# K of four heads made in the Strassen stage ahead of attention, in a fused transformer layer on eight cores

## The chip, the cores and the metric

The kernel runs on the 8 cores of one Trainium2 chip. Each core computes half of the tokens of one of four sequences; the cores run the same program and exchange nothing. A time is the device time, in microseconds, of the slowest core from start to end. The time given for a kernel is the median of its runs. Engines: PE (TensorE, matmuls; PEld is its weight load), DVE (VectorE), ACT (ScalarE), POOL (GpSimd), SP (SyncE, here a queue of DMAs).

## The reference

For x of 4 sequences, 2048 tokens, width D = 2048, 16 heads of 128, hidden width 5632:

```
x = x + attn(layernorm(x))            # q, k, v = x @ Wq, x @ Wk, x @ Wv
    scores = (q k^T) * tril(ones)     # masked scores become 0, not -inf
    attn   = softmax(scores / sqrt(2048)) @ v @ Wo
x = x + ffn(layernorm(x))
    xq = int8-round(x);  x1, x3 = xq @ w13;  g = relu(x1)^2 * x3
    out = int8-round(rmsnorm(g)) @ w2
```

A masked score is 0 and so adds exp(0) = 1 to the softmax sum and its row of v to the result. The kernel adds these parts apart, as constants and as suffix sums of v.

## The kernel before, in words

A core keeps its sequence's normalized tokens, transposed, in `lnx` (bf16, 16 chunks of 128 features by 2048 tokens). The token blocks are permuted so that the 1024 tokens it answers for come first. Stages, in order on PE:

1. **Transposes and the first projections** (`PRE`): tokens are normalized and transposed; V of heads 0 to 3 is made by plain matmuls, with three tiles of K and Q of head 0.
2. **The Strassen stage** (`v_product`, L861 on): V of heads 4 to 15. A *unit* is 512 tokens by 512 columns of Wv (four heads) over all 2048 features, in 7 products instead of 8. A product is 16 matmuls of a 128x128 stationary operand with 256 moving columns, so a unit is 112. A *group* is the four units of one set of weights: `NVG` = 3 groups, `NSV` = 12 units. DVE makes the weight sums of a group (`v_sum1`, `v_sums67`, `v_sums34`) in the last unit of the group before, and the sums of token quarters (`token_form`) where they can't be reused. ACT copies each finished quarter to `stage` (`clear_v`), and SP writes it to DRAM (`vsp`). POOL adds the fifth and second product (`nsum`) and issues the weight loads. A group's V comes back to `vt` four heads before it is needed.
3. **Attention** (`STEPS`, L903 on): 16 heads of 12 steps. A step is one row block of keys of each parity against w queries: w is 512, 384, 256, 128 in steps 0 to 3, 512 in steps 4 to 8, and 384, 256, 128 in steps 9 to 11. On PE a step k is, in this order: the two score matmuls of step k+1 (L845, L847); some *filler* matmuls; in step 7 (and in step 1 for the head before) two matmuls of softmax sums (L772, L773); and the two value matmuls of step k (L928), which need the exponentials of step k. The filler is the projection of later tiles: a tile ("K", h, b) or ("Q", h, b) is 128 columns of head h for tokens 512b to 512b+511, 16 matmuls of 512 columns (L729). `MAIN[h]` lists the tiles made during head h; a head before has six of them, 96 matmuls, in all but heads 0, 4, 8, 12 (which also have an "S" tile of suffix sums, 56 matmuls of 8 columns, `UNITS` 14) and head 15 (K, K and two pieces of the output projection). `fill_counts` spreads them: 4 in step 11, the rest evenly over steps 0 to 10. For 96 that is 8, 8, 9, 8, 8, 9, 8, 8, 9, 8, 9, 4.
4. **Output projection, layer norm, and the feed-forward part** with its own Strassen products (L1060), then w2 (L1101).

Around a step in attention, each engine has a written order. DVE, in the loop of `vector_program` at its end: the mask of step k+1 (L1496, steps 0 to 3 and 8 to 11 only), then the column sum of step k (L1442 to L1446, steps 4 to 11), and then, step by step, the ends of a head: `head_pv` (L1471), `head_recip` (L1478, four pieces: at steps 8, 10, and at steps 1 and 2 of the next head), `high_low` at step 11 (L1457, L1459), `low` (L1463), `head_out` (L1485, at steps 0 and 3 of the next head). ACT: the exponential of step k (L1197), then the copies of the tiles that end in step k (L1125, L1127). POOL: the other column sums (L588 to L602). Scores go in turn to banks 2, 3 and 6, 7 of PSUM, filler tiles to banks 0 and 1, the value matmuls to 4 and 5.

SP's queue takes the stores of the stage, then the loads of `vt`, then the loads of later stages, in program order, each behind its wait. POOL's queue issues `wqk` for head h+2 after the column sum of step 4 of head h.

Of the kernel before, what the change touches and what calls it, by code (L numbers as in the profile page):

```python
# [7 lines left out]
F32 = mybir.dt.float32  # L8
# [129 lines left out]
NVG, NSV = 3, 12  # L138
# [3 lines left out]
VROWS = [0, 1, 2, 3, 3, 2, 1, 0, 0, 1, 2, 3]  # L142
FRESH = [_n for _n in range(NSV) if _n not in (4, 5, 8, 9)]
# [4 lines left out]
def form_count(m, n):  # L148

    source = {4: 3, 5: 2, 8: 7, 9: 6}.get(n, n)  # L150
    return FORM[(m, source)]
# [22 lines left out]
def build_program():  # L174
# [13 lines left out]
    vsp_d = nc.dram_tensor("vsp", [NVG, 128, NB * 256], F32, kind="ExternalOutput").ap()  # L188

# [53 lines left out]
    vs67 = [place(f"vs67{i}", (180 + 8 * i) * KIB, 2 * 8 * 256, BF16) for i in range(2)]  # L243
# [196 lines left out]
    def v_weights(n):  # L440
        return wv if n // 4 == 1 else wvb
# [28 lines left out]
    def sync_program(sy):  # L470
# [6 lines left out]
        for n in range(NSV):  # L477
            for r, kind in ((1, "T"), (0, "R")):
                b = 4 * VROWS[n] + 2 * r
                sy.wait_ge(a_v, v_cleared(kind, n))  # L480
                sy.dma_start(vsp_d[n // 4][:, b * 256:b * 256 + 512],
                             stage[n % 2][r][:].bitcast(F32)).then_inc(d_vs[n % 2][r], 16)
        for i in range(2):
            for r in range(2):
                sy.wait_ge(d_vs[i][r], 16 * (NSV // 2))
# [50 lines left out]
    def gpsimd_program(g):  # L536
# [67 lines left out]
        for h in range(H):  # L604
# [19 lines left out]
            g.wait_ge(p_pj, last_index("K", h) + 1)  # L624
# [78 lines left out]
    def tensor_program(t):  # L703
        def project(n):
# [125 lines left out]
        def scores(h, k):  # L830
# [19 lines left out]
        def v_product(m, n):  # L850
# [27 lines left out]
            o = v_bank({1: "R", 2: "Q", 3: "P", 4: "Q", 5: "P", 6: "T", 7: "R"}[m], n) * 512  # L878
            for c in range(DC // 2):
# [236 lines left out]
    def scalar_program(s):  # L1116
# [32 lines left out]
        def clear_v(kind, n):  # L1149
# [7 lines left out]
            side = 0 if kind in "RQ" else 256  # L1157
            if n >= 2 and kind in "PQ":
                s.wait_ge(d_vs[n % 2][r], 16 * (n // 2))
            s.activation(stage[n % 2][r][:].rearrange("p (j w) -> p j w", w=512)[:, :, side:side + 256],  # L1160
# [21 lines left out]
        def exponentials(h, k):  # L1182
# [11 lines left out]
                b0 = 2 + 4 * ((K + 1) % 2)  # L1194
# [108 lines left out]
    def vector_program(v):  # L1303
# [34 lines left out]
        def v_sum1(g):  # L1338
            w = as_quarter_pair(v_weights(4 * g))
            v.wait_ge(d_wvg[g], 16)  # L1340
            if g == 0:
                v.wait_ge(a_xh, 14)
            else:
                v.wait_ge(p_v, VM[(1, 4 * g - 1)])
            v.tensor_tensor(as_quarter(vs1[:]), w[:, 0:8, 0:256], w[:, 8:16, 256:512],
                            op=ADD).then_inc(v_vs1, 1)

        def v_sums67(g):
            w = as_quarter_pair(v_weights(4 * g))
# [98 lines left out]
        def high_low(h):  # L1448
# [41 lines left out]
        def mask(K):  # L1490
# [3 lines left out]
            b0 = 2 + 4 * ((K + 1) % 2)  # L1494
# [352 lines left out]
```

## Time and profile before

| | us |
|---|---|
| median of 3 runs | 1698.88 |
| fastest run, and slowest | 1695.17, 1900.34 |
| the profiled execution | 1695.01 |
| its span (slowest core; all: 1688.4 to 1693.4) | 1693.4 |
| PE busy | 1673.4 (99%) |
| DVE busy | 1101.1 (65%) |
| ACT, POOL busy | 540.4 (32%), 507.5 (30%) |

The span runs from the first to the last instruction of core 2; 1.6 us of the execution's time lie around it. A busy PE is modelled time: a 512-column matmul shows as 379 ns, while successive ones start closer than that. So PE's pace is read from how many matmuls a stretch holds, and not from its busy share. The granted TensorE clock was 0.999 to 1.000 of full on every core.

### The profile page before, as it was taken

To read this page: it belongs to the slowest core of one execution; us is meant where nothing else is said; L and a number is where in the kernel's file an instruction comes from. 1 tells how busy PE (TensorE), PEld (TensorE's weight loads), DVE (VectorE), ACT (ScalarE), POOL (GpSimd) and SP (SyncE) were. 2 spreads that over 40 slices of the span, in tenths; PEclk is the share of its full clock that TensorE was granted. 3 is DMA by queue.
4 is the path that set the end of the run, shared out by engine and by line. 5 is a ranking of instruction groups with operands and counts; after the bars stand their busy time and mean duration, and the time that the engine had idled before them with its cause. 6 is when DMAs were issued, how large, how long until landed. Compare 5 with 4: busy or idle time off the path is not lost.

```text
span 1693.4 us, 28072 instructions; the slowest of 8 cores (1688.4 to 1693.4 us)
## 1 busy us (share of the span) xinstructions
PE 1673.4 (99%) x8991; PEld 845.4 (50%) x8991; DVE 1101.1 (65%) x1614; ACT 540.4 (32%) x796; POOL 507.5 (30%) x533
## 2 busy tenths in 40 slices
PE   8999999999999999999999999999999999999999
PEld 4468885444444444444444444444444444444444
DVE  5786645777786867788777676767676579651001
ACT  3532224444444444424324444443434310000000
POOL 2011015656565564620033333333333320000000
PEclk9999999999999999999999999999999999999999
DMA  9761314222333155298454444445444739389121
GB/s 225 253 100 56 83 51 113 43 42 67 51 76 51 26 90 86 63 187 233 140 100 90 85 93 83 92 83 93 82 93 82 137 67 179 115 149 190 60 75 50
DMA packets 43580, 170.87 MB, mean 101 GB/s; under 512 B 16176, under 2 KB 16432, under 8 KB 28464
## 3 DMA queue, kind: packets, MB, share of 16 engines
q0 software_dynamic: 14832, 118.53, 38.2%
q1 hardware_dynamic: 28464, 50.03, 9.2%
q8 instruction: 78, 1.28, 0.3%
q14 instruction: 62, 0.51, 0.1%
q10 hardware_dynamic: 144, 0.52, 0.1%
HBM read 245.65 MB, written 23.07 MB: 159 GB/s over the span
## 4 chain that ended last, share of the span: by engine, by line
PE 91%; DMA 5%; DVE 2%; issue 1%; DVEq 1%; ACT 0%; POOL 0%; ACTq 0%; POOLq 0%
PE PS L1060 26%; PE PS L729 19%; PE PS L1101 18%; PE PS L887 9%; PE PS L958 5%; PE PS L1007 4%; PE PS L928 4%; DMA xin<-xt 2%; PE PS L845 2%; DMA wo<-wo 2%; PE PS L847 2%; DVE bst L1329 1%; PE PS L1029 1%; PE PS L720 1%; DMA slab<-w 1%
## 5 line engine op out<-in xcount | busy, mean ns | idle before, releaser
L729 PE MATMUL PS<-lnx,wqk 128*128 128x512 bf16 x1536 | 361.9, 379 | 0.0
L1101 PE MATMUL PS<-w2s,arena 128*128 128x512 bf16 x1408 | 304.4, 379 | 0.0
L729 PEld LDWEIGHTS PS<-lnx,wqk 128*128 128x128 bf16 x1536 | 148.7, 98 | 163.4
L1101 PEld LDWEIGHTS PS<-w2s,arena 128*128 128x128 bf16 x1408 | 137.8, 98 | 166.3 <-issue 0.6
L1197 ACT ACTIVATE eb<-PS 128x1024 bf16<-128x1024 f32 x192 | 153.8, 809 | 74.4 <-DVE PS L1496 50.3
L651 POOL TENSOR_TENSOR sqacc<-sqacc,sq 128x512 f32<-128x512 f32 x86 | 112.3, 1306 | 170.6 <-ACT sq L1242 161.9
L591 POOL TENSOR_TENSOR csum<-csum,eb 128x512 f32<-128x512 f32 (+3 forms) x112 | 115.9, 1035 | 115.4 <-ACT eb L1197 111.4
L1602 DVE TENSOR_TENSOR arena<-PS,rt 128x512 bf16<-128x512 f32 x88 | 60.8, 691 | 135.7 <-ACT rt L1251 92.8
L1717 DVE SCALAR_TENSOR_TENSOR ot<-PS,cols,ot 128x512 f32<-128x512 f32 x32 | 24.0, 751 | 179.7 <-PE PS L1101 179.7
L1060 PE MATMUL PS<-xs,slab 128*128 128x512 bf16 x608 | 137.4, 379 | 0.0
L1060 PE MATMUL PS<-xqfm,ws 128*128 128x512 bf16 x608 | 137.4, 379 | 0.0
L1060 PE MATMUL PS<-xqfm,slab 128*128 128x512 bf16 x608 | 137.4, 379 | 0.0
L1478 DVE RECIPROCAL rz<-PS 128x256 f32<-128x256 f32 x64 | 112.5, 1758 | 7.6 <-PE PS L773 2.1
L958 PE MATMUL PS<-wo,att 128*128 128x512 bf16 x482 | 104.8, 379 | 2.2 <-DMA wo<-wo 1.4
L666 POOL TENSOR_TENSOR msum<-m5s,msum 128x512 f32<-128x512 f32 x38 | 51.5, 1356 | 166.2 <-ACT msum L1281 166.2
L1496 DVE TENSOR_TENSOR PS<-PS,masks_sb 128x256 f32<-128x256 f32 x128 | 53.9, 421 | 66.3 <-PE PS L847 64.7
L1242 ACT ACTIVATE sq<-arena 128x512 f32<-128x512 bf16 x88 | 55.2, 628 | 126.3 <-DVE arena L1602 126.3
L1060 PEld LDWEIGHTS PS<-xqfm,slab 128*128 128x128 bf16 x608 | 59.4, 98 | 71.9 <-issue 0.4
L1060 PEld LDWEIGHTS PS<-xqfm,ws 128*128 128x128 bf16 x608 | 59.5, 98 | 71.7
L1060 PEld LDWEIGHTS PS<-xs,slab 128*128 128x128 bf16 x608 | 59.5, 98 | 71.7
L928 PE MATMUL PS<-eb,vt 128*128 128x512 bf16 (+3 forms) x384 | 93.7, 326 | 0.7 <-ACT eb L1197 0.7
L1444 DVE TENSOR_TENSOR csum<-csum,eb 128x512 f32<-128x512 f32 x64 | 72.7, 1135 | 24.2 <-ACT eb L1197 19.9
(180 smaller groups left out, 2358.7 us busy)
## 6 DMA issues: line engine op xcount, KB each, us to landing
slab<-w POOLq DMA_DIRECT2D x44, 1024.0 KB, 8.8
w2s<-w POOLq DMA_DIRECT2D x16, 1408.0 KB, 21.3
wqk<-wqk POOLq DMA_DIRECT2D x16, 1024.0 KB, 10.4
xin<-xt POOLq DMA_DIRECT2D x15, 1024.0 KB, 28.7
wo<-wo POOLq DMA_DIRECT2D x4, 2048.0 KB, 16.7
x1s<-xt SPq DMA_DIRECT2D x8, 1024.0 KB, 5.8
x1sp<-x1s SPq DMA_DIRECT2D x8, 1024.0 KB, 4.8
ot<-x1sp SPq DMA_DIRECT2D x32, 256.0 KB, 7.8
```

What stands on the lines that cost most here:

```text
L591: g.tensor_tensor(a, a, e[:, 512:512 + w], op=ADD).then_inc(g_sum2, 1)
L651: g.tensor_tensor(acc, acc, sq[t % 2][:], op=ADD).then_inc(g_acc, 1)
L729: ins = t.matmul(bank(pb), wqk[a % 2][:, w0 + c * 128:w0 + c * 128 + 128], lnx[:, c * T + b * 512:c * T + b * 512 + 512], start=(c == 0), ...
L887: ins = t.matmul(PS[:, o + j * 256:o + j * 256 + 256], rows, weight(c), start=(c == 0 and j == 0 and m in (1, 2, 5)), stop=(c == DC // 2 - ...
L928: ins = t.matmul(PS[:, (4 + half) * 512 + o0:(4 + half) * 512 + o0 + w], vb[:, (x * NQB + i) * 512 + hh * 128:(x * NQB + i) * 512 + hh * 1 ...
L958: ins = t.matmul(bank(wo_bank(n)), att[:, c * TQ + tc * 128:c * TQ + tc * 128 + 128], wo[e][:, c * 512:c * 512 + 512], start=(c == 0), sto ...
L1007: ins = t.matmul(bank(b0 + x), slab[slab_of(fb)][:, x * D + c * 128:x * D + c * 128 + 128], xqfm[:, hf * 8192 + c * 512:hf * 8192 + c * 51 ...
L1060: ins = t.matmul(out, wgt[:, c * 128:c * 128 + 128], act[:, c * 512:c * 512 + 512], start=(c == 0 and m in (1, 2, 5)), stop=(c == DC // 2 ...
L1101: ins = t.matmul(bank(b), arena[:, f * TQ + hf * 512 + j * 128:f * TQ + hf * 512 + j * 128 + 128], w2s[slot][:, (f % 11) * 512:(f % 11) * ...
L1197: s.activation(dst, src, AF.Exp, scale=ISC).then_inc(a_exp, 1)
L1444: v.tensor_tensor(a, a, e[:, 0:hi - lo], op=ADD).then_inc(v_sum, 1)
L1478: ins = v.reciprocal(rz[half][:, piece * 256:piece * 256 + 256], PS[:, (4 + half) * 512 + piece * 256:(4 + half) * 512 + piece * 256 + 256])
```

## The change

Four heads, `KHEADS` = 2, 6, 10, 13, get their K for tokens 512 to 2047 in the Strassen stage. A fourth group of three units (12 to 14, `VROWS` 3, 2, 1) uses the four heads' K weights in place of a group of Wv. There the weights are the stationary operand and 256 tokens the moving one, so the result comes out transposed as `kf` wants it. It is written to `ksp` and loaded into `kf` one head ahead. The tiles ("K", h, 1), ("K", h, 2), ("K", h, 3) of these heads leave the filler, and ("K", h+1, 1) moves from head h+1 to head h, behind its other tiles.

So 12 tiles (192 matmuls of 512 columns) go and 3 units (336 matmuls of 256 columns) come. Heads 1, 2, 3, 5, 6, 7, 9, 10, 11, 13, 14 have 80 filler matmuls instead of 96, and head 12 has 94 units of filler instead of 110; heads 0, 4, 8 and 15 keep theirs. For 80, `fill_counts` gives 6, 7, 7, 7, 7, 7, 7, 7, 7, 7, 7, 4. POOL issues four loads of K weights in its loop at n = 9. The parity of the units and of the buffers `stage`, `vs67` and the score banks is turned with the odd count of units.

```
+KHEADS = [2, 6, 10, 13]
...
+    m = [x for x in m if not (x[0] == "K" and x[1] in KHEADS and x[2] > 0)]
+    if _h - 1 in KHEADS:
+        m.remove(("K", _h, 1))
+    if _h in KHEADS:
+        m.append(("K", _h + 1, 1))
     MAIN.append(m)
...
+def last_weight_tile(h):
+    return max(last_index("Q", h), last_index("K", h))
...
-NVG, NSV = 3, 12
+NVG, NSV = 3, 15
-VROWS = [0, 1, 2, 3, 3, 2, 1, 0, 0, 1, 2, 3]
-FRESH = [_n for _n in range(NSV) if _n not in (4, 5, 8, 9)]
+VROWS = [0, 1, 2, 3, 3, 2, 1, 0, 0, 1, 2, 3, 3, 2, 1]
+FRESH = [_n for _n in range(NSV) if _n not in (4, 5, 8, 9, 12, 13)]
...
+    ksp_d = nc.dram_tensor("ksp", [4, 128, T // 2], F32, kind="ExternalOutput").ap()
...
-    vs67 = [place(f"vs67{i}", (180 + 8 * i) * KIB, 2 * 8 * 256, BF16) for i in range(2)]
+    vs67 = [place(f"vs67{i}", (188 - 8 * i) * KIB, 2 * 8 * 256, BF16) for i in range(2)]
...
     def v_weights(n):
-        return wv if n // 4 == 1 else wvb
+        return wv if n // 4 in (1, 3) else wvb
@@ SP @@
+                if n // 4 == NVG:
+                    heads = ksp_d[2 * r:2 * r + 2].rearrange("h p w -> p h w")
+                    sy.dma_start(heads[:, :, 256 * VROWS[n]:256 * VROWS[n] + 256],
+                                 stage[(n + 1) % 2][r][:].bitcast(F32)...).then_inc(d_vs[(n + 1) % 2][r], 16)
+                    continue
...
         sy.dma_start(vt[1][:].bitcast(F32), vsp_d[0]).then_inc(d_vt[0], 16)
+        def load_k(x):
+            h = KHEADS[x]
+            sy.wait_ge(p_s, (h - 1) * NS)
+            sy.dma_start(kf[h % 2][:].bitcast(F32)[:, 256:1024], ksp_d[x][:, 256:1024]).then_inc(d_kf[x], 16)
+        load_k(0)
         for g in range(2, 4):
             sy.wait_ge(p_pv, 4 * (g - 1) * NS)
             sy.dma_start(vt[g % 2][:].bitcast(F32), vsp_d[g - 1]).then_inc(d_vt[g - 1], 16)
+            load_k(g - 1)
+        load_k(3)
@@ POOL @@
+            if n == 9:
+                g.wait_ge(p_v, VM[(7, 7)])
+                for x, h in enumerate(KHEADS):
+                    g.dma_start(wv[:, x * D:(x + 1) * D], wqk_d[h][:, D:2 * D]).then_inc(d_wvg[3], 16)
...
-            g.wait_ge(p_pj, last_index("K", h) + 1)
+            g.wait_ge(p_pj, last_weight_tile(h) + 1)
@@ PE: filler after the stage, and scores @@
-                    t.wait_ge(a_v, v_cleared("PQ"[pb], NSV - 1))
+                    t.wait_ge(a_v, v_cleared("PQ"[pb], NSV - 2))
...
-            if k == 0:
+            if k == 0 and h in KHEADS:
+                t.wait_ge(d_kf[KHEADS.index(h)], 16)
+                t.wait_ge(a_pj, max(CLEARED[("K", h, 0)], CLEARED[("Q", h, 0)]))
+            elif k == 0:
...
-            elif k == FIRST[4]:
+            elif k == FIRST[4] and h not in KHEADS:
-            b0 = 2 + 4 * ((K + 1) % 2)
+            b0 = 2 + 4 * (K % 2)
@@ v_product @@
+            if n // 4 == NVG:
+                ...
+                for j, head in enumerate((first, second)):
+                    for c in range(DC // 2):
+                        if m in (3, 4):
+                            at = (c + (8 if m == 4 else 0)) * T + b * 128
+                            rows = lnx[:, at:at + 256]
+                        else:
+                            rows = form_of(m, n)[:, c * 256:c * 256 + 256]
+                        ins = t.matmul(PS[:, o + j * 256:o + j * 256 + 256],
+                                       head[:, c * 128:c * 128 + 128], rows, ...)
+                ins.then_inc(p_v, 1)
+                return
@@ DVE, weight sums of the new group; in_heads and k_half are views of wv, two heads by 1024 columns @@
         def v_sum1(g):
-            v.wait_ge(d_wvg[g], 16)
+            v.wait_ge(d_wvg[g], 64 if g == NVG else 16)
...
+            if g == NVG:
+                v.tensor_tensor(in_heads(vs1[:], 1024), k_half(0, 0), k_half(1, 1), op=ADD).then_inc(v_vs1, 1)
+                return
@@ v_sums67 and v_sums34 likewise: two operations each @@
-            if n in (3, 7):
+            if n in (3, 7, 11):
                 v_sums67(n // 4 + 1)
                 v_sums34(n // 4 + 1)
                 v_sum1(n // 4 + 1)
```

## Rows read from the trace of the kernel before

**Rows 1.** The page: span, and busy time of each engine.
```profile
span 1693.4 us, 28072 instructions; the slowest of 8 cores (1688.4 to 1693.4 us)
PE 1673.4 (99%) x8991; PEld 845.4 (50%) x8991; DVE 1101.1 (65%) x1614; ACT 540.4 (32%) x796; POOL 507.5 (30%) x533
```
**Rows 2.** Chain of waits (start us, us, what): Strassen stage, then one K tile.
```profile
111.43 143.23 PE PS L887 x1312
255.09 3.45 PE PS L729 x16
```
**Rows 3.** Windows: head 5, 96 filler matmuls: PE, PEld, DVE, ACT, POOL busy (count), clock, DMA.
```profile
408.64:438.03 29.39, 29.39 (x150) 14.13 (x148) 22.70 (x28) 12.77 (x19) 17.73 (x19) 1.00 0.23 37
```
**Rows 4.** Timeline (start us, us), PE, steps 0 to 2 of head 6.
```profile
437.86 1.89 PE L729 MATMUL PS<-lnx,wqk 128*128 128x512 bf16 x8
439.59 0.59 PE L928 MATMUL PS<-eb,vt 128*128 128x512 bf16 x2
...
444.78 0.38 PE L928 MATMUL PS<-eb,vt 128*128 128x256 bf16 x2
```
**Rows 5.** Timeline, DVE, from step 8 of head 5 to step 2 of head 6.
```profile
429.48 0.43 DVE L1496 TENSOR_TENSOR PS<-PS,masks_sb 128x256 f32<-128x256 f32 x1 [1.60 <-PE PS L847]
430.01 1.54 DVE L1444 TENSOR_TENSOR csum<-csum,eb 128x512 f32<-128x512 f32 x1
...
434.81 0.42 DVE L1446 SCALAR_TENSOR_TENSOR csum<-eb,csum 128x256 f32<-128x256 bf16 x1
435.32 1.76 DVE L1478 RECIPROCAL rz<-PS 128x256 f32<-128x256 f32 x1
437.00 0.41 DVE L1496 TENSOR_TENSOR PS<-PS,masks_sb 128x256 f32<-128x256 f32 x1
...
439.01 0.43 DVE L1496 TENSOR_TENSOR PS<-PS,masks_sb 128x256 f32<-128x256 f32 x1
...
442.59 0.42 DVE L1496 TENSOR_TENSOR PS<-PS,masks_sb 128x256 f32<-128x256 f32 x1
```
**Rows 6.** Timeline, ACT, in the same stretch.
```profile
428.63 1.02 ACT L1197 ACTIVATE eb<-PS 128x1024 bf16<-128x1024 f32 x1
...
437.69 0.60 ACT L1127 ACTIVATE qf<-PS 128x512 bf16<-128x512 f32 x1 [2.27 <-PE PS L729]
438.18 1.02 ACT L1197 ACTIVATE eb<-PS 128x1024 bf16<-128x1024 f32 x1
439.75 0.81 ACT L1197 ACTIVATE eb<-PS 128x768 bf16<-128x768 f32 x1 [0.55 <-DVE PS L1496]
...
443.32 0.60 ACT L1197 ACTIVATE eb<-PS 128x512 bf16<-128x512 f32 x1 [0.50 <-DVE PS L1496]
```
**Rows 7.** Timeline, head 15: exponential ends late, PE waits for it.
```profile
726.91 0.38 ACT L1197 ACTIVATE eb<-PS 128x256 bf16<-128x256 f32 x1 [0.83 <-PE PS L928]
727.44 0.27 PE L928 MATMUL PS<-eb,vt 128*128 128x128 bf16 x2 [0.69 <-ACT eb L1197]
```
**Rows 8.** L1444: all of its instructions (ns, min/median/max); then one in head 8.
```profile
L1444 DVE TENSOR_TENSOR csum<-csum,eb x64: 691/938/2050, 272.8 to 723.7; 128x512 f32<-128x512 f32 x64
...
518.97 0.69 DVE L1444 TENSOR_TENSOR csum<-csum,eb 128x512 f32<-128x512 f32 x1
```
**Rows 9.** Timeline, step 2 of head 8: ACT, then PE.
```profile
502.10 0.60 ACT L1197 ACTIVATE eb<-PS 128x512 bf16<-128x512 f32 x1 [0.50 <-PE PS L847]
...
502.84 0.38 PE L928 MATMUL PS<-eb,vt 128*128 128x256 bf16 x2
```
**Rows 10.** Timeline, last unit of a group: first and last weight sum, unit 8 begins.
```profile
195.04 1.21 DVE L1353 TENSOR_TENSOR vs<-wvb 128x2048 bf16<-128x2048 bf16 x1
...
199.84 2.29 DVE L1345 TENSOR_TENSOR vs<-wvb 128x2048 bf16<-128x2048 bf16 x1
...
205.59 1.91 PE L887 MATMUL PS<-vs,tok 128*128 128x256 bf16 x16
```
**Rows 11.** DMA issues by line: count, KB each, median us to landing.
```profile
wqk<-wqk POOLq DMA_DIRECT2D x16, 1024.0 KB, 10.4
...
vt<-vsp SPq DMA_DIRECT2D x3, 2048.0 KB, 10.8
wvb<-wv POOLq DMA_DIRECT2D x2, 2048.0 KB, 17.8
wv_sb<-wv POOLq DMA_DIRECT2D x4, 512.0 KB, 22.5
```

More of the change, by code:

```diff
@@ L148, in form_count @@
 def form_count(m, n):
-    source = {4: 3, 5: 2, 8: 7, 9: 6}.get(n, n)
+    source = {4: 3, 5: 2, 8: 7, 9: 6, 12: 11, 13: 10}.get(n, n)
     return FORM[(m, source)]
@@ L308, in build_program @@
     d_wv0 = [sem(f"d_wv0{i}") for i in range(4)]
-    d_wvg = [sem(f"d_wvg{i}") for i in range(NVG)]
+    d_wvg = [sem(f"d_wvg{i}") for i in range(NVG + 1)]
     d_vs = [[sem(f"d_vs{i}{r}") for r in range(2)] for i in range(2)]
+    d_kf = [sem(f"d_kf{i}") for i in range(4)]
     d_vt = [sem(f"d_vt{i}") for i in range(NVG)]
@@ L480, in sync_program @@
                 sy.wait_ge(a_v, v_cleared(kind, n))
+                if n // 4 == NVG:
+                    heads = ksp_d[2 * r:2 * r + 2].rearrange("h p w -> p h w")
+                    sy.dma_start(heads[:, :, 256 * VROWS[n]:256 * VROWS[n] + 256],
+                                 stage[(n + 1) % 2][r][:].bitcast(F32).rearrange("p (h w) -> p h w", w=256)
+                                 ).then_inc(d_vs[(n + 1) % 2][r], 16)
+                    continue
                 sy.dma_start(vsp_d[n // 4][:, b * 256:b * 256 + 512],
-                             stage[n % 2][r][:].bitcast(F32)).then_inc(d_vs[n % 2][r], 16)
+                             stage[(n + 1) % 2][r][:].bitcast(F32)).then_inc(d_vs[(n + 1) % 2][r], 16)
         for i in range(2):
             for r in range(2):
-                sy.wait_ge(d_vs[i][r], 16 * (NSV // 2))
+                sy.wait_ge(d_vs[i][r], 16 * (NSV // 2 + i))
         sy.wait_ge(p_v, len(VPROD))
         sy.dma_start(vt[1][:].bitcast(F32), vsp_d[0]).then_inc(d_vt[0], 16)
+        def load_k(x):
[3 more added lines that the diff above has]
+        load_k(0)
         for g in range(2, 4):
@@ L878, in v_product @@
             o = v_bank({1: "R", 2: "Q", 3: "P", 4: "Q", 5: "P", 6: "T", 7: "R"}[m], n) * 512
+            if n // 4 == NVG:
+                first = {2: w[:, 0:1024], 5: w[:, 5120:6144], 3: w[:, 4096:5120], 4: w[:, 1024:2048],
+                         1: vs1[:, 0:1024], 6: vs67[1][:, 0:1024], 7: vs67[1][:, 2048:3072]}[m]
+                second = {2: w[:, 2048:3072], 5: w[:, 7168:8192], 3: w[:, 6144:7168], 4: w[:, 3072:4096],
+                          1: vs1[:, 1024:2048], 6: vs67[1][:, 1024:2048], 7: vs67[1][:, 3072:4096]}[m]
+                for j, head in enumerate((first, second)):
[5 more added lines that the diff above has]
+                            rows = form_of(m, n)[:, c * 256:c * 256 + 256]
+                        ins = t.matmul(PS[:, o + j * 256:o + j * 256 + 256], head[:, c * 128:c * 128 + 128], rows,
+                                       start=(c == 0 and j == 0 and m in (1, 2, 5)),
+                                       stop=(c == DC // 2 - 1 and j == 1), skip_group_check=True)
+                ins.then_inc(p_v, 1)
+                return
             for c in range(DC // 2):
@@ L1157, in clear_v @@
             side = 0 if kind in "RQ" else 256
+            if n // 4 == NVG:
+                r, side = (0 if kind in "RQ" else 1), (0 if kind in "RP" else 256)
             if n >= 2 and kind in "PQ":
-                s.wait_ge(d_vs[n % 2][r], 16 * (n // 2))
-            s.activation(stage[n % 2][r][:].rearrange("p (j w) -> p j w", w=512)[:, :, side:side + 256],
+                s.wait_ge(d_vs[(n + 1) % 2][r], 16 * (n // 2))
+            s.activation(stage[(n + 1) % 2][r][:].rearrange("p (j w) -> p j w", w=512)[:, :, side:side + 256],
                          bank(v_bank(kind, n)).rearrange("p (j w) -> p j w", w=256),
@@ L1349, in v_sums67 @@
             w = as_quarter_pair(v_weights(4 * g))
-            v.wait_ge(d_wvg[g], 16)
-            if g == 2:
-                v.wait_ge(p_v, VM[(7, 3)])
+            v.wait_ge(d_wvg[g], 64 if g == NVG else 16)
+            if g >= 2:
+                v.wait_ge(p_v, VM[(7, 4 * g - 5)])
+            if g == NVG:
+                v.tensor_tensor(in_heads(vs67[1][:, 0:2048], 1024), k_half(0, 0), k_half(0, 1), op=ADD)
+                v.tensor_tensor(in_heads(vs67[1][:, 2048:4096], 1024), k_half(1, 0), k_half(1, 1),
+                                op=ADD).then_inc(v_vs67, 1)
+                return
             v.tensor_tensor(as_quarter(vs67[g % 2][:, 0:2048]), w[:, 0:8, 0:256], w[:, 0:8, 256:512], op=ADD)
@@ L1359, in v_sums34 @@
             v.wait_ge(v_vs67, g + 1)
-            if g > 0:
-                v.wait_ge(d_wvg[g], 16)
+            if g == NVG:
+                v.tensor_tensor(k_half(0, 1), k_half(0, 1), k_half(1, 1), op=SUB)
+                v.tensor_tensor(k_half(1, 0), k_half(1, 0), k_half(0, 0), op=SUB).then_inc(v_vs34, 1)
+                return
             v.tensor_tensor(w[:, 0:8, 256:512], w[:, 0:8, 256:512], w[:, 8:16, 256:512], op=SUB)
@@ L1364, in v_sums34, with in_heads, k_half @@
                             op=SUB).then_inc(v_vs34, 1)
+        def in_heads(x, w):
+            return x.rearrange("p (h w) -> p h w", w=w)
+        def k_half(c, pair):
+            return in_heads(wv[:], D)[:, 2 * pair:2 * pair + 2, 1024 * c:1024 * c + 1024]
         def as_quarter_pair(x):
```

6 lines of the change are left out of this document (3 added, 3 removed).

## The prediction

> **What bounds the kernel now.** I read the page first, then the chain of waits, then windows over heads of attention, then the timeline of each engine around one change of heads. The page has PE busy for 99% of the span [rows 1], which says only that PE rarely stands still. The chain gives the pace: 16 matmuls of 512 columns in 3.45 us, 0.2159 us each, and 1312 of 256 columns in 143.23 us, 0.1092 us each, with no break [rows 2]. In attention, head 5 holds 96 filler matmuls, 36 matmuls' worth of scores and values (2 x 2 per step, the widths of the 12 steps adding up to 9 times 512) and 4 of sums: 136 x 0.2159 = 29.36 us, and its period is 29.39 us [rows 3]. So PE sets the time there, with nothing left over, and work taken off PE is worth its full time only as long as the others keep up. DVE is the next: busy 22.7 us of these 29.4, against 17.7 for POOL and 12.8 for ACT [rows 3].
>
> DVE's load is not even. From step 8 of a head into step 2 of the next, the timeline shows not one idle mark on DVE after the mask at 429.48: masks, column sums, reciprocals and the ends of the head follow one another [rows 5]. A mask must be done before ACT's exponential, and that before PE's value matmuls. I call this the DVE chain. Against it stands PE's path through the same steps. In step 0, the exponential runs from 438.18 to 439.20, and PE takes the values at 439.59 [rows 4, 6]. Where PE did wait, in head 15, it began 0.15 us after the exponential's end (726.91 + 0.38, then 727.44) [rows 7]. So the margin in step 0 is 439.59 - 439.35 = 0.24 us. In step 2 it is 444.78 - (443.32 + 0.60 + 0.15) = 0.71 us [rows 4, 6].
>
> **The change on PE.** Removed: 12 tiles of 16 matmuls, 192 x 0.2159 = 41.45 us. Added: 3 units of 112, 336 x 0.1092 = 36.68 us. Weights stand still and tokens move in the new units, but stationary and moving shapes are those of the rows, so I take their pace. Net **-4.77 us**. All else is whether PE stays fed.
>
> **In the Strassen stage**, the boundary to the new group copies the two before: the last weight sum ends at 199.84 + 2.29 = 202.13 and unit 8 begins at 205.59 [rows 10], a cover of 3.5 us. The new sums are as many and as large. Their loads are four, issued by POOL after the seventh product of unit 7. A unit is 112 x 0.1092 = 12.23 us, a product 1.75, so that product ends at about 205.59 + 5 x 1.75 = 214.3. The same bytes as one group's weights landed in 17.8 us [rows 11], so about 232, and DVE wants them in unit 11, from 205.59 + 3 x 12.23 = 242.3 on. POOL's issues stand ahead of unit 9's addition, which is due a whole product group later. Cost nothing; bounded by 0 and, if the four loads went one after another, by the first rival below. The stores of the new units go through SP as before. They and the turned banks and buffers keep the old distances. ACT loses 12 tile copies and gains 12 stage copies. Zero.
>
> **SP and K loads.** `load_k` stands ahead of later `vt` loads in SP's queue, and each waits on scores of an earlier head than the `vt` load behind it needs to be due. 2048 KB of `vt` took 10.8 us [rows 11]; `kf` brings 384 KB and has a head of over 25 us for it. PE's new wait at step 0 of the four heads holds all of PE, but ends long before. Zero. POOL's `wqk` wait ends at step 4 or 5 now; it stands behind four steps' sums and ahead of the next one, whose exponential is no earlier. Zero.
>
> **At the changes of heads** the loss comes. With 80 instead of 96, steps 8 to 11 have 25 filler matmuls for 30, step 0 has 6 for 8, steps 1 and 2 have 14 for 17. Times in this part count from the mask of step 9 (429.48). PE takes the values of step 0 after 10.11 us now [rows 4, 5], and would after 10.11 - 7 x 0.2159 = 8.60. The chain: the mask of step 0 starts 7.52 us after that of step 9 (437.00), a mask's start to its exponential's is 0.74 us (439.01 to 439.75), the exponential 1.02, PE 0.15 [rows 5 to 7]: 9.43. That would be a wait of 0.83 us. But the column sum that opens the chain took 1.54 us there, and once 0.69 [rows 5, 8]. It is long where POOL adds at the same time, and POOL does so because ACT's copy of a K tile pushed the exponential of step 8 to 428.63, next to it [rows 6]. With 80 no tile ends in step 7. The masks of steps 8 and 9 are then 12.5 x 0.2159 = 2.70 us apart on PE's path, so that exponential starts 2.70 - 0.74 = 1.96 us ahead of the mask of step 9, not 0.85, ends 0.94 ahead of it, and POOL's addition of about 1.1 us is over when DVE's sum starts: -0.85. Back come about 0.32 (the sum at 434.81 may meet POOL instead) and 0.2 (scores of step 11 as the new limit): 7.19 us to the mask, PE not before 9.10, a wait of **0.50 us**. Step 2: mask to mask 5.59 (437.00 to 442.59), 0.73 + 0.60 + 0.15 to PE: 7.19 + 7.07 = 14.26. PE gets there 5.19 - 3 x 0.2159 = 4.54 after step 0: 13.64, so up to 0.62, and 0.33 if POOL hinders less (3.3 us for mask to mask is seen at other heads); I take **0.45**. Together 0.95 for a change with 80 on both sides. There are seven such (1-2, 2-3, 5-6, 6-7, 9-10, 10-11, 13-14): 6.65 us.
>
> Four changes have 80 (once 94 before) only behind them (0-1, 4-5, 8-9, 12-13): step 0 loses 0.43 against its 0.24 of margin, 0.19; step 2 has lost 1.08 in all against 0.71, 0.37 in total: 1.5 us. Three have 80 only ahead and the S tile or 94 behind (3-4, 7-8, 11-12). Head 8 shows no margin in step 2 today: 502.10 + 0.60 + 0.15 = 502.85 against 502.84 [rows 9]. PE comes 5 x 0.2159 = 1.08 sooner and the chain about 0.5: 0.6 each, 1.8 us. The change 14-15 has 10 and 11 in the first steps: zero. Sum: 6.65 + 1.5 + 1.8 = 9.95 us of new waits, against 4.77 saved: **+5.2 us**. Against the profiled execution's 1695.0 that is 1700.2. The median of the runs before was 1698.9, with 1695.2 the fastest, so the profiled one is at the fast end.
>
> Bounds: below, a chain without any meeting of POOL and DVE, 7.52 - 0.85 = 6.67: step 0 then ties (8.58 against 8.60) and is left with the copy of the last tile, due 0.19; step 2 loses 0.13. 7 x 0.32 and half of the 3.3: 3.9, net -0.9, 1694.1. Above, the chain of 7.80 us that rows of other heads give where the same column sum takes 1.26 and a later one more: 1.11 + 0.62 = 1.73, seven times, and 0.6 seven times: 16.3, net +11.5, 1706.5.
>
> On that column sum, the Trainium skill (SBUF — State Buffer, on SBUF's two separate sides) has a rule: VectorE with two SBUF inputs and GpSimd share a port pair as an exclusive lock, and the one that comes second blocks for the whole instruction. By it the new timing frees that sum altogether, and the seven changes cost 6.65 us; if a busy POOL only slowed DVE in general, the 1.54 would stay and they would cost 7 x 1.45 = 10.2.
>
> **The rivals.** *The cover holds.* PE's saving comes through whole, 1695.0 - 4.8 = **1690.2**; up to 1694 with the tie of the lower bound. For it: ACT and POOL have room, DVE has 22.7 us of work for a period of 120 x 0.2159 = 25.9. Against it: a margin of 0.24 us where 1.51 is taken away. *The chain keeps its full length*, POOL meeting DVE as now: 0.83 + 0.62 = 1.45 x 7 + 3.3 = 13.5, net +8.7, **1703.7**, to 1706.5. For it: the lengths at head after head agree within 0.3 us. Against: the timing of POOL shifts. *The four K loads come late* and the kernel is slower by over 2%. The 512 KB rows took 22.5 us each [rows 11]; if the four went one after another, they would land at 214 + 90 = 304, and the sums take another 7 us (195.04 to 202.13, [rows 10]), against unit 12's start at 205.6 + 4 x 12.23 = 254.5: a wait of 57 us, **1757**. It decides from a landing at about 254.5 - 7 = 247 on. Against it: those rows lie in the crowded start, with sixteen token blocks in flight; `wvb` alone took 17.8 for all four's bytes.
>
> **Chances.** Forecast, 1696 to 1702: 0.5. Cover holds, 1690 to 1695: 0.25. Full chain, 1702 to 1707: 0.2. Late loads, 0.02; the rest is unnamed. Both signs have weight, so the forecast's own range of 1696 to 1702 stands beside the whole one, 1689 to 1707. Two per cent, about what a measurement tells from no change, is 34 us: no case but the late loads reaches it. Faster 0.01, within 0.96, slower 0.03.
>
> **What would show it.** In the changed kernel's profile: attention starts 36.7 us later; PE's L729 count is 1344; idle marks on PE ahead of the value matmuls (L928) by ACT's exponential, in steps 0 and 2 of the heads with 80, together 7 to 13 us; periods of 26.9 us where both neighbours have 80, not 25.9; no idle mark on DVE from step 8 to step 2, and the column sum of step 8 at 0.69 us. Wrong would be: periods of 25.9 (the cover holds), 27.4 (the full chain), a wait of PE in the Strassen stage on a weight sum, or a pace of the new units other than 12.23 us.

## The result and the profile after

The changed kernel takes 1701.04 us (median of 8 runs, 1699.25 to 1702.78) against 1695.27 for the kernel before (median of its 8). Some executions are slow, with a lower granted clock on the cores of one die; every ratio leaves them out. The ratio is **1.0032, interval 1.0022 to 1.0042**: 5.4 us slower, where 1700.2 was predicted from a net of +5.2. The next sections show which terms of that sum were right, which were not, and why the errors did not show in the total.

The page of the changed kernel: its span, the busy time of each engine, the chain by engine, and the two groups in which the prediction wanted to see the change. In a group line the figures behind the bar are busy us and mean ns, then idle us just before the group and who ended it.

```profile
span 1699.1 us, 28484 instructions; the slowest of 8 cores (1693.6 to 1699.1 us)
PE 1673.8 (99%) x9135; PEld 857.3 (50%) x9135; DVE 1107.0 (65%) x1636; ACT 546.2 (32%) x802; POOL 520.0 (31%) x540
PE 83%; DMA 4%; DVE 4%; DVEq 4%; issue 2%; ACT 1%; POOL 1%; ACTq 0%; POOLq 0%
L760 PE MATMUL PS<-lnx,wqk 128*128 128x512 bf16 x1344 | 321.5, 380 | 0.0
L979 PE MATMUL PS<-eb,vt 128*128 128x512 bf16 (+3 forms) x384 | 93.8, 326 | 6.0 <-ACT eb L1250 5.0
```

PE is at 99% as before [rows 1], and its busy time did not fall by the 4.77 us of matmul work that was saved: a matmul's modelled end stretches over part of a wait, so busy time hides these waits. The chain of waits shows them. In the changed kernel it runs 83% over PE and 8% over DVE and its sequencer; the kernel before had 91% and 3% there. The filler (now L760) has its 1344 matmuls, and the value matmuls (now L979) stand idle 6.0 us, 5.0 of them ended by the exponential (L1250); in the kernel before that figure was 0.7.

The same chain in order of time (start us, us, what), through the Strassen stage:

```profile
112.09 143.23 PE PS L938 x1312
255.32 5.24 PE PS L925 x48
260.56 3.49 PE PS L938 x32
264.05 27.95 PE PS L925 x256
```

The first line is that of [rows 2], unchanged. The new group follows without a gap: 5.24 + 3.49 + 27.95 = 36.68 us for 336 matmuls, 0.1092 us each.

The rest is attention. From the first to the last value matmuls the kernel before needs 464.04 us, the changed one 431.81 to 432.02 on six cores. PE's work there fell by 41.45, to 422.59. So **9.3 us of new waits** stand in attention: -41.45 + 36.68 + 9.3 = +4.5 us. The slowest core's span rose by 5.7. It started the Strassen stage 0.7 us later and lost 1.6 us to a dip of the clock (last section); what follows attention took 1.1 us less than on the slowest core before, and its length differs by more than that from core to core of either kernel (2.7 us before, 3.6 after). The dip is not what made the kernel slower: core 5 has none and its span is 1699.0 us.

Windows over head 10 and head 6 (columns as in [rows 3]), both with 80 filler matmuls and with such heads on either side:

```profile
577.52:604.37 26.85, 26.26 (x132) 12.36 (x133) 21.49 (x28) 12.31 (x17) 17.97 (x20) 1.00 0.21 40
466.33:493.24 26.91, 26.41 (x132) 12.30 (x133) 21.62 (x28) 12.41 (x17) 17.97 (x20) 1.00 0.21 40
```

PE alone would need 120 x 0.2159 = 25.91 us; the periods are 26.85 and 26.91. DVE is busy 21.5 of them. No engine but PE looks full, and still PE waits almost 1 us per head. The timeline of the change from head 5 to head 6 (the one shown before the change in [rows 4 to 6]) has the reason. DVE:

```profile
457.25 0.43 DVE L1566 TENSOR_TENSOR PS<-PS,masks_sb 128x256 f32<-128x256 f32 x1 [1.23 <-PE PS L881]
457.77 1.11 DVE L1514 TENSOR_TENSOR csum<-csum,eb 128x512 f32<-128x512 f32 x1
458.97 1.76 DVE L1548 RECIPROCAL rz<-PS 128x256 f32<-128x256 f32 x1
460.65 0.41 DVE L1566 TENSOR_TENSOR PS<-PS,masks_sb 128x256 f32<-128x256 f32 x1
...
462.14 0.43 DVE L1516 SCALAR_TENSOR_TENSOR csum<-eb,csum 128x256 f32<-128x256 bf16 x1
462.66 1.76 DVE L1548 RECIPROCAL rz<-PS 128x256 f32<-128x256 f32 x1
464.33 0.41 DVE L1566 TENSOR_TENSOR PS<-PS,masks_sb 128x256 f32<-128x256 f32 x1
...
469.62 0.42 DVE L1566 TENSOR_TENSOR PS<-PS,masks_sb 128x256 f32<-128x256 f32 x1
```

The mask of step 9 stands at 457.25, that of step 0 at 464.33, that of step 2 at 469.62, and after the first line nothing carries an idle mark. ACT and PE in the same stretch:

```profile
453.67 0.60 ACT L1176 ACTIVATE kf<-PS 128x512 bf16<-128x512 f32 x1 [2.64 <-PE PS L760]
454.17 2.15 ACT L1250 ACTIVATE eb<-PS 128x1024 bf16<-128x1024 f32 x2
...
465.05 1.02 ACT L1250 ACTIVATE eb<-PS 128x1024 bf16<-128x1024 f32 x1
...
470.36 0.60 ACT L1250 ACTIVATE eb<-PS 128x512 bf16<-128x512 f32 x1 [2.47 <-DVE PS L1566]
...
464.55 1.46 PE L760 MATMUL PS<-lnx,wqk 128*128 128x512 bf16 x6
466.33 0.59 PE L979 MATMUL PS<-eb,vt 128*128 128x512 bf16 x2 [0.32 <-ACT eb L1250]
...
471.10 0.38 PE L979 MATMUL PS<-eb,vt 128*128 128x256 bf16 x2
```

At step 0 the exponential ends at 466.07 and PE starts at 466.33, with the mark [0.32 <-ACT eb L1250]. At step 2 it ends at 470.96 and PE starts 0.14 us later. So PE follows the chain mask, exponential, values. Measured as the distance of value matmuls less the matmuls between them (in step 2 of head 12, by the idle mark on PE), the waits of one core that the kernel before does not have come to this (us):

```
                                 step 0          step 2               predicted
7 changes, 80 on both sides      0.49 to 0.78    0.24 (six), 0.43     0.50 and 0.45
4 changes, 80 behind only        0.29 each       0.09 to 0.36         0.19 and 0.18
3 changes, 80 ahead only         0.00 to 0.12    0.35, 0.36, 0.86     0.6 for both
sum                              5.8 + 1.8 + 1.8, and 0.15 elsewhere = 9.5    9.95
```

The 0.86 is at the change from head 11 to head 12. Head 15 of the kernel before had 0.3 us of waits that are gone, so the table agrees with the 9.3 us of the whole stretch.

### The profile page after: what moved, and what is told of

Read it like the earlier page. It is cut to its first block, busy times and chain, and to the rows that moved or that the text cites. A ratio compares the mean times of both kernels' runs of the same rounds, so it can differ in the third digit from the quotient of the medians.

```text
span 1699.1 us, 28484 instructions; the slowest of 8 cores (1693.6 to 1699.1 us)
## 1 busy us (share of the span) xinstructions
PE 1673.8 (99%) x9135; PEld 857.3 (50%) x9135; DVE 1107.0 (65%) x1636; ACT 546.2 (32%) x802; POOL 520.0 (31%) x540
## 4 chain that ended last, share of the span: by engine, by line
PE 83%; DMA 4%; DVE 4%; DVEq 4%; issue 2%; ACT 1%; POOL 1%; ACTq 0%; POOLq 0%
PE PS L1111 26%; PE PS L1152 18%; PE PS L760 11%; PE PS L938 9%; PE PS L1009 5%; PE PS L1058 4%; PE PS L979 3%; DMA xin<-xt 2%; PE PS L925 2%; DVEq L1510 2%; DMA wo<-wo 2%; PE PS L879 1%; PE PS L881 1%; DVE bst L1382 1%; DVEq L1547 1%
## 5 line engine op out<-in xcount | busy, mean ns | idle before, releaser
L760 PE MATMUL PS<-lnx,wqk 128*128 128x512 bf16 x1344 | 321.5, 380 | 0.0
L760 PEld LDWEIGHTS PS<-lnx,wqk 128*128 128x128 bf16 x1344 | 130.1, 98 | 141.6 <-issue 1.4
L1250 ACT ACTIVATE eb<-PS 128x1024 bf16<-128x1024 f32 x192 | 154.6, 810 | 114.3 <-DVE PS L1566 65.3
L622 POOL TENSOR_TENSOR csum<-csum,eb 128x512 f32<-128x512 f32 (+3 forms) x112 | 120.8, 1078 | 85.3 <-ACT eb L1250 78.1
L979 PE MATMUL PS<-eb,vt 128*128 128x512 bf16 (+3 forms) x384 | 93.8, 326 | 6.0 <-ACT eb L1250 5.0
L1302 ACT ACTIVATE rt<-PS 128x512 f32<-128x512 f32 x88 | 52.5, 596 | 107.7 <-DVE msum L1716 56.0
```

Of the source, the lines that this page charges most:

```text
L622: g.tensor_tensor(a, a, e[:, 512:512 + w], op=ADD).then_inc(g_sum2, 1)
L760: ins = t.matmul(bank(pb), wqk[a % 2][:, w0 + c * 128:w0 + c * 128 + 128], lnx[:, c * T + b * 512:c * T + b * 512 + 512], start=(c == 0), ...
L979: ins = t.matmul(PS[:, (4 + half) * 512 + o0:(4 + half) * 512 + o0 + w], vb[:, (x * NQB + i) * 512 + hh * 128:(x * NQB + i) * 512 + hh * 1 ...
L1250: s.activation(dst, src, AF.Exp, scale=ISC).then_inc(a_exp, 1)
```

## The experiments

My theory after the comparison: PE waits at the changes of heads because the DVE chain from mask to mask is longer than what is left of PE's path through the same steps; both reciprocals (1.76 us each) stand in it. Its rivals: the new products, loads and waits ahead of attention disturb attention (then thin filler alone costs nothing); or a general load of DVE counts, and not its place (then moving work of DVE, or filler, within a head changes nothing). Each ratio is against the kernel before, with its interval. The runs with the copy behind the exponential, the doubled reciprocal and the filler moved further ran beside one set of runs of the kernel before (median 1694.58), the other four beside another (1694.77).

**One part of the change alone.** The twelve K tiles are taken out of the kernel before and nothing is added, so K of heads 2, 6, 10 and 13 is not computed for tokens 512 to 2047. The order of the other tiles is that of the change.

```diff
+KHEADS = [2, 6, 10, 13]
...
+    m = [x for x in m if not (x[0] == "K" and x[1] in KHEADS and x[2] > 0)]
+    if _h - 1 in KHEADS:
+        m.remove(("K", _h, 1))
+    if _h in KHEADS:
+        m.append(("K", _h + 1, 1))
     MAIN.append(m)
...
```

> The kernel before with the twelve K tiles left out of the filler exactly as in the change (same 80-matmul heads, same order), but with no new units, no K loads and no store of K: K of heads 2, 6, 10, 13 for tokens 512 to 2047 is not computed. If the new waits come from the thinner filler alone: attention (first to last value matmuls) 431.9 us as in the changed kernel, and 1695.3 - 41.4 + 9.3 = 1663.2 us. If the K loads, the new wait at step 0 or the turned banks have a part in the waits: attention shorter than 431.9 and the time between 1653.8 (no waits) and 1663.

It took 1663.32 us (median of six; 1661.94 is the median of the four that count in the ratio), ratio 0.9802 (0.9779 to 0.9824), attention 430.5 us. PE's matmuls alone would need 422.59, so thin filler by itself costs 7.9 of the 9.3 us of waits. DVE and POOL at the change from head 1 to head 2 (core 3):

```profile
308.94 1.11 DVE L1452 TENSOR_TENSOR csum<-csum,eb 128x512 f32<-128x512 f32 x1
...
306.56 2.95 POOL L597 TENSOR_TENSOR csum<-csum,eb 128x512 f32<-128x512 f32 x2 [1.60 <-ACT eb L1205]
```

The remaining 1.4 us appear only with the rest of the change, as 0.1 to 0.3 at step 0 of heads 2, 7, 8 and 14 and at step 2 or 3 of heads 5, 6 and 10. One piece of it is visible in the changed kernel at the same change of heads, where POOL pauses 0.43 us between two additions:

```profile
346.09 1.16 POOL L622 TENSOR_TENSOR csum<-csum,eb 128x512 f32<-128x512 f32 x1 [0.43 <-POOL csum L622]
...
346.40 1.40 DVE L1514 TENSOR_TENSOR csum<-csum,eb 128x512 f32<-128x512 f32 x1
```

The sum on DVE is 1.40 us there for 1.11, and step 0 of head 2 waits 0.78 us for 0.49. The pause itself is no mark of the new loads, as the last section shows. The first rival explains at most these 1.4 us; the theory's figure of 431.9 for this run was too high by the same amount.

**The reciprocals out of the chain**, in the changed kernel and in the kernel before. Half 0 of the sums that feed them is taken at step 5, not step 7, and the reciprocals go from steps 8 and 10 to 5 and 6, where PE's path is long. DVE does the same work.

```diff
-                if k == 7:
+                if k == (5 if h < H - 1 else 7):
                     sums(h, 0)
-                elif k == 8 and h < H - 1:
+                elif k == 5 and h < H - 1:
                     head_recip(h, 0, 0)
-                elif k == 10 and h < H - 1:
+                elif k == 6 and h < H - 1:
```

> The changed kernel with the softmax sums of the first half moved from step 7 to step 5 and the two reciprocals on them from steps 8 and 10 to steps 5 and 6, where DVE has idle marks; nothing else, the result is the same. Theory (DVE's chain from the mask of step 9 to the mask of step 2 sets the new waits): the chain is 3.4 us shorter, the waits of steps 0 and 2 go except for 0.29 us at step 0 of the 11 heads with 80, which the copy of the last tile sets: 1701.0 - 9.3 + 3.2 = 1694.9 us, attention about 425.8 us. Rival (the waits are ACT's: copies and exponentials come late by themselves, DVE is incidental): no change, 1701. Second rival (the early sums wait for POOL's low part and stop PE in step 5): slower than 1701.

> The same two moves in the kernel before, where PE shows no waits at changes of heads. Theory: nothing to win, 1695.3 within 0.5 us, attention 464.0 us. Rival (the move is good in itself, whatever the filler): faster by about the same 6 us as in the changed kernel.

In the changed kernel this gave 1695.14 us, 1.000 (0.9989 to 1.0011), attention 427.6 to 428.3: 4.0 us of the 9.3 are gone. The time meets the 1694.9 expected, but by luck: attention was expected at 425.8 and fell by two thirds of the 6.1 us. The other 1.9 us of the 5.9 lie outside these waits, and what they are was not followed up. In the kernel before it gave 1694.29, 0.9994 (0.9984 to 1.0005), attention 464.03: nothing, since PE never waited there. So the place of 3.5 us of DVE work decides, and only where PE's path is short. The chain is broken, as DVE's timeline at the change from head 10 to 11 shows by its idle marks:

```profile
595.08 0.43 DVE L1566 TENSOR_TENSOR PS<-PS,masks_sb 128x256 f32<-128x256 f32 x1 [0.21 <-PE PS L881]
...
597.24 0.43 DVE L1566 TENSOR_TENSOR PS<-PS,masks_sb 128x256 f32<-128x256 f32 x1 [1.21 <-PE PS L881]
...
598.09 0.60 ACT L1176 ACTIVATE kf<-PS 128x512 bf16<-128x512 f32 x1 [1.88 <-PE PS L760]
598.59 1.02 ACT L1250 ACTIVATE eb<-PS 128x1024 bf16<-128x1024 f32 x1
...
598.27 1.46 PE L760 MATMUL PS<-lnx,wqk 128*128 128x512 bf16 x6
599.85 0.59 PE L979 MATMUL PS<-eb,vt 128*128 128x512 bf16 x2
```

But step 0 still waits: at ten of the eleven changes to a head with 80 the value matmuls come 2.02 us after those of step 11 (2.18 at the eleventh), where the matmuls between them need 1.73. Not DVE but ACT is late there. It copies the head's last K or Q tile (598.09 to 598.69) just ahead of the exponential of step 0 (598.59), after a wait for that tile's last filler matmuls (its mark names PE L760). The 0.29 us look like this copy; the next run tests it.

**That copy behind the exponential**, on top of the edit before:

```diff
                 if h * NS + k > 0:
                     exponentials(h, k)
+                if k == 0 and h > 0:
+                    for x in tiles_done(h - 1, NS - 1):
+                        evacuate(x)
                 for x in tiles_done(h, k):
-                    if x[0] != "O":
+                    if x[0] != "O" and k < NS - 1:
                         evacuate(x)
```

> The changed kernel with the early reciprocals of the first experiment, and ACT's copy of the last tile of a head moved behind the exponential of step 0 of the next head (the result is the same). Theory (what is left at step 0, 0.29 us in 11 heads, is that copy): 1695.1 - 3.2 = 1691.9 us; step 0 of the heads with 80 begins its value matmuls 1.73 us after those of step 11. Rival (the rest is the mask's): 1695.

It took 1690.29 us, 0.9976 (0.9966 to 0.9986), attention 423.2, 0.6 us above the 422.59 of a change without new waits. At the same change of heads:

```profile
594.90 1.03 ACT L1250 ACTIVATE eb<-PS 128x1024 bf16<-128x1024 f32 x1 [1.78 <-DVE PS L1569]
595.82 0.59 ACT L1176 ACTIVATE kf<-PS 128x512 bf16<-128x512 f32 x1
...
595.18 1.46 PE L760 MATMUL PS<-lnx,wqk 128*128 128x512 bf16 x6
596.48 0.59 PE L979 MATMUL PS<-eb,vt 128*128 128x512 bf16 x2
```

The order of ACT is turned round, and the step has its natural 1.73 us. So nearly the whole loss in attention is three instructions of DVE and ACT standing in the wrong place: 4.0 us for two reciprocals, 4.7 for a copy, of the 9.3. The copy was worth more than the 3.2 us expected (1691.9 in time), since small waits in later steps went with it, as the 0.08 us in step 2 of most of these heads. The 1.4 us that thin filler alone did not bring are gone too, so those were waits on the same chain or copy.

**One suspected cost doubled.** The first reciprocal, at step 8, is done twice.

```diff
                 elif k == 8 and h < H - 1:
                     head_recip(h, 0, 0)
+                    head_recip(h, 0, 0)
```

> The changed kernel with the reciprocal of step 8 done twice (1.68 us more on DVE at the head of the chain, in 15 heads; the result is the same). Theory (the chain sets the waits): each change of heads with 80 on both sides waits 1.68 us longer at step 0 (7 of them), those with one side thick 1.0 to 1.5 (8 of them): 1701 + 12 + about 9 = 1722 us, and at step 2 nothing more. Rival (DVE has room in the stretch, the waits are ACT's): under 3 us more, 1704 at most.

It took 1724.82 us, 1.0179 (1.0157 to 1.0201), where 1722 was expected; attention 455.6. The periods of heads 2, 3 and 10 are 28.51, 28.49 and 28.49 us against 26.66, 26.82 and 26.85: +1.72 on average, for 1.76 us of work added. DVE at the change from head 5 to 6:

```profile
463.54 3.59 DVE L1548 RECIPROCAL rz<-PS 128x256 f32<-128x256 f32 x2
467.05 0.41 DVE L1566 TENSOR_TENSOR PS<-PS,masks_sb 128x256 f32<-128x256 f32 x1
```

DVE work in these steps goes one to one into the time. A load of DVE in general could not do it: DVE's 21.5 us of work left it over 5 us per head. One thing came otherwise than I had it. Most of the added wait does not stand at step 0 but two steps earlier: the values of step 10 come 3.30 us after those of step 9 instead of 1.95, since the mask of step 10 (467.05) is the one right behind the doubled reciprocal. At step 0 another 0.36 to 0.47 us are added in heads 3, 6, 7, 10, 11 and 14, and almost nothing in head 2.

**The filler moved to where the chain is.** The 80 matmuls stay 80. They are dealt out by hand, as in the heads with 96 at the changes (steps 8 to 11 get 30 and steps 0 to 2 get 25), and 5 per step in steps 3 to 7.

```diff
+        if total == 80:
+            per = [8, 8, 9, 5, 5, 5, 5, 5, 9, 8, 9, 4]
+            upto = [sum(per[:k]) for k in range(NS + 1)]
```

> The changed kernel with the same 80 filler matmuls spread otherwise: 8, 8, 9 in steps 0 to 2, 5 each in steps 3 to 7, 9, 8, 9, 4 in steps 8 to 11, so the steps around a change of heads are as long as with 96. The result is the same. Theory (a chain of fixed length against PE's path through steps 8 to 2): the waits go, 1701.0 - 9.3 = 1691.7 us, up to 2 us more if steps 3 to 7, now shorter, wait for their exponentials. Rival (a head of 80 is too little work for DVE's and ACT's work in a head, wherever it stands): the waits only move, 1701.

It took **1689.88 us, 0.9967 (0.9954 to 0.998)**, attention 423.2. This beats both kernels: by its ratio 5.6 us off the kernel before (4.9 by the medians), and 11.2 off the changed one by the medians. Of these 11.2 us, 8.8 are waits in attention. The 0.6 us above 422.59 are mainly in head 12, whose 94 units were not moved. The chain by engine, the value matmuls, the wait in head 12 and the window over head 10:

```profile
PE 91%; DMA 4%; DVE 2%; issue 1%; POOL 1%; ACT 1%; DVEq 0%; ACTq 0%; POOLq 0%
L982 PE MATMUL PS<-eb,vt 128*128 128x512 bf16 (+3 forms) x384 | 93.7, 326 | 1.1 <-ACT eb L1253 1.1
...
627.36 0.38 PE L982 MATMUL PS<-eb,vt 128*128 128x256 bf16 x2 [0.56 <-ACT eb L1253]
...
570.74:596.67 25.93, 25.93 (x133) 12.59 (x132) 21.39 (x29) 12.31 (x17) 17.60 (x20) 1.00 0.26 41
```

The period is PE's 25.9 us, as the rival "the cover holds" had it; the chain is back at 91% PE. Nothing of DVE's or ACT's work was touched. The rival of the general load is out.

**The same, further.** How thin can the middle be?

```diff
-            per = [8, 8, 9, 5, 5, 5, 5, 5, 9, 8, 9, 4]
+            per = [10, 9, 10, 3, 3, 3, 3, 3, 11, 10, 11, 4]
```

> The changed kernel with the 80 filler matmuls spread 10, 9, 10, 3, 3, 3, 3, 3, 11, 10, 11, 4 (the result is the same). It asks how thin steps 3 to 7 may be. If DVE's 22.7 us of work per head are all that counts: no waits, 1689.9 us as with 5 each, and some 10 more matmuls per head could still be taken from them. If steps 3 to 7 have a pace of their own (an exponential, its column sums on DVE and POOL, the reciprocals left over from the head before): waits of 0.3 to 1 us per head there, 1692 to 1700.

It took 1699.39 us, 1.0029 (1.0019 to 1.004), attention 432.35. Hardly more than one step waits: the values of step 4 come 2.02 us after those of step 3 where 1.19 is natural, 0.83 per head. Head 6 of this kernel:

```profile
472.46 0.27 PE L982 MATMUL PS<-eb,vt 128*128 128x128 bf16 x2
...
474.45 0.59 PE L982 MATMUL PS<-eb,vt 128*128 128x512 bf16 x2 [0.63 <-ACT eb L1253]
...
472.69 0.60 ACT L1179 ACTIVATE kf<-PS 128x512 bf16<-128x512 f32 x1 [0.37 <-PE PS L763]
473.18 1.93 ACT L1253 ACTIVATE eb<-PS 128x1024 bf16<-128x1024 f32 x2
```

The second tile of the head now ends in step 3, the step with the narrowest exponential, and its copy at 472.69 holds the wide exponential of step 4 back to 473.18. It is the copy again, in another place. Steps 5 and 6, with as little filler but no copy, take 1.51 us and do not wait. So by these rows it isn't the amount of filler in a step that is at its limit, but what ACT does between a step's scores and its values. No run moved this copy to test it. The waits expected here, 0.3 to 1 us per head and 1692 to 1700 us, came.

## Where the prediction was right and where not

- **PE's work, -4.77 us.** Right: the tiles' 41.45 us are what the PE-only periods give back (29.38 to 25.93 us, twelve tiles of 3.45), and the new units took 36.68 us at 0.1092 each.
- **The Strassen stage, 0.** Right. Its loads landed in 12.6 us each; the lines of the changed kernel's DMA issues (as [rows 11]) are below. The rival of the late loads had no place: it needed a landing 33 us after the issue.

```profile
wv_sb<-wqk POOLq DMA_DIRECT2D x4, 512.0 KB, 12.6
kf<-ksp SPq DMA_DIRECT2D x4, 384.0 KB, 3.2
```

- **SP and the K loads, 0.** Right: `kf` lands 3.2 us after its issue, and heads 2, 6, 10 and 13 show no wait ahead of their scores.
- **Where PE would wait, and for whom.** Right: steps 0 and 2 of the changes of heads, the exponential behind the mask, no idle mark on DVE in between, periods of 26.66, 26.91 and 26.85 us in the heads 2, 6 and 10 (80 on both sides) for a predicted 26.9. Taking the reciprocals out of the chain took 4.0 of the 9.3 us away, doubling a part of it gave 1.72 us per head for 1.76, so the mechanism was tested.
- **Sizes at the seven full changes.** Mask of step 9 to mask of step 0: 7.08 us (464.33 - 457.25) for a predicted 7.19. This is a hit by errors that cancel. The step that failed is "POOL's addition of about 1.1 us is over when DVE's sum starts": the sum of step 8 took 1.11 us, not 0.69, so 0.43 us were saved where 0.85 had been counted; against that, neither the 0.32 for a second meeting (the sum at 462.14 took 0.43) nor the 0.2 for later scores came. I had put one addition of POOL next to DVE's sum. POOL had two behind one another, those of steps 7 and 8. With 80 no tile ends in step 7, as I had it, but one ends in step 6. ACT waits for its last matmuls and copies it at 453.67, and so the exponential of step 7 starts at 454.17 and that of step 8 directly behind it (the two lines of ACT above). The copy moved by one step, and POOL was late by one addition more:

```profile
455.39 2.94 POOL L622 TENSOR_TENSOR csum<-csum,eb 128x512 f32<-128x512 f32 x2 [1.88 <-ACT eb L1250]
```

- **Mask to mask, 5.59 us predicted for step 0 to step 2.** 5.29 measured (469.62 - 464.33), and step 2 waited 0.24 in six of seven places, not 0.45: that term was too large by 1.3 us in all. The 0.45 lay between 0.62, from the whole 5.59 of the kernel before, and 0.33 for less of POOL; nothing but a guess chose between them.
- **The last tile's copy.** Missed as a cause. It was in the lower bound only, as what is left when the chain gives way. In the forecast the chain alone set step 0. Without the chain step 0 still waits 0.29 us (the experiment with early reciprocals), so the two lie one behind the other at the same place. The four changes with 80 behind only waited 0.29 each, not 0.19, and their 0.29 stayed when the reciprocals left the chain and went when the copy moved: there the predicted wait was near, and its cause, the mask, was the wrong one.
- **0.15 us from the exponential's end to PE.** 0.26 at step 0 and 0.14 at step 2. The row of head 15 [rows 7] was a fair source for the second alone.
- **Sum of waits, 9.95 us.** 9.3 measured. By groups of changes 5.8 for 6.65, 1.8 for 1.5, and 1.8 for 1.8, the last with 0.94 of it at one change of three. Step 2 was counted too high and some of the steps 0 too low, and 1.4 of the 9.3 come only with the rest of the change, for which the prediction had zero.
- **Rivals.** The cover didn't hold; that it would hold with the same 80 matmuls dealt out otherwise (1689.88 us, against the rival's 1690.2) I had not seen. I had read "where the chain is" and "how much filler there is" from the same rows and never asked whether the second could be moved to the first. The full chain, 27.4 us per period, did not come either.

On the column sum the trace lets one read what POOL does to DVE. The sum ends 0.55 us behind the end of POOL's addition in four places: 458.88 behind 458.33 and 347.80 behind 347.25 in the changed kernel, 310.05 behind 309.51 in the kernel with the tiles taken out alone, and 431.55 behind 431.00 in the kernel before. It is the same for all such sums (L1444) on core 2 of the kernel before: 44 of the 64 take more than 0.69 us, and each of them ends 0.55 or 0.56 us behind the end of a POOL instruction; the other 20 take 0.69. Which of the two goes first is not told by the recorded starts alone: where POOL had only a DMA issue between, its addition began at 421.50, 0.3 us after DVE's sum (421.18), and the sum still ended 0.56 behind it, 2.05 us long.

The Trainium skill (SBUF — State Buffer, "SBUF: two separate sides") has VectorE with two SBUF inputs and GpSimd lock one another out for a whole instruction, and these places agree. The section also gives the lock to whichever starts first; by the recorded starts the sum at 421.18 does not show that. It was my use of it that failed, by assuming which of POOL's additions would be there.

## What to carry to other kernels

When filler is thinned out, don't compare totals of engines; take the stretch with the densest chain on the second engine, measure it from first to last instruction, and compare it with the first engine's path through the same steps. If the path is shorter, there are repairs before the change is given up: put the filler where the chain is (-11.2 us here against the even deal), or move the chain's work to steps with room and let a copy follow the instruction that somebody waits for (-10.8 together); in attention both gave 8.8 us. And where two estimates of a chain are built from several small corrections, check each against the trace after: here a chain right to 0.11 us held three terms that were wrong by 0.20 to 0.42.

## What the runs showed of the hardware

**A short dip of the clock.** In head 12 of the changed kernel cores 3 and 4 ran 3.4 us at half the clock. Windows over this stretch, first core 3, then core 2, which had the same waits (columns as in [rows 3]):

```profile
637.40:640.80 3.40, 3.40 (x16) 1.39 (x14) 3.21 (x4) 2.45 (x4) 2.84 (x5) 0.51 1.03 190
635.10:638.50 3.40, 3.40 (x24) 1.62 (x22) 3.21 (x4) 2.38 (x4) 2.84 (x5) 1.00 0.95 161
```

16 matmuls for 24 in the same time, at a granted clock of 0.51, which is the level of 1.2 GHz. Ahead of it on core 3:

```profile
634.29 0.95 PE L775 MATMUL PS<-ind,vt 128*128 128x8 bf16 x32
636.11 0.38 PE L979 MATMUL PS<-eb,vt 128*128 128x256 bf16 x2 [0.86 <-ACT eb L1250]
638.44 0.63 PE L879 MATMUL PS<-qf,kf 128*128 128x512 bf16 x1
639.29 2.60 PE L760 MATMUL PS<-lnx,wqk 128*128 128x512 bf16 x8
```

32 matmuls of 8 columns, then a wait of 0.86 us; then matmuls of 0.63 us. It cost 1.6 us. With the doubled reciprocal two cores did the same in the same head, and their attention is 1.7 us longer than that of the other six. No other core of any profile has an attention longer than its neighbours' by more than 0.7 us. Whether the narrow matmuls, the wait or both bring it about was not tried, and what sets cores 3 and 4 apart from core 2 I did not find in the trace. The cost, 1.6 us, is twice the wait that stands ahead of the dip; that the wait brought it about is not shown.

**A pause of POOL.** The pause of 0.43 us between two additions of POOL, with its input long there, is in the changed kernel and also where the tiles alone are taken out. There it stands in step 1 of heads 2 and 12, and head 2 waits no longer than heads 6 and 10 (0.49 and 0.24 us):

```profile
319.04 1.28 POOL L608 TENSOR_TENSOR csum<-csum,eb 128x512 f32<-128x512 f32 x1 [0.43 <-POOL csum L603]
```

In each kernel it is at the same places on all eight cores. Counted through POOL's records, waits and DMA issues included, it comes after 192, 576 and 832 instructions in the changed kernel and after 192 and 704 with the tiles alone taken out: each a multiple of 64, though not every multiple of 64 has one. In the changed kernel the first falls into step 8 of head 1, ahead of the change to head 2. So this piece of the 1.4 us, 0.29 us of wait, comes from the place of an instruction in POOL's program and not from a load that disturbs. This is read from the traces, and no run moved it on purpose. What POOL does in the pause stays open, as does what starts the rest of the 1.4 us.
